# Eight cores of an attention and channel-mixing layer: later squares, paired PV matmuls, mixing one tile behind on four buffers, and own rooms for the last block's rows and weights

### Which function is being tuned?

```python
xn = (x - mean) / sqrt(var + 1e-5) * gamma
q, k, v = xn @ Wq, split(xn @ Wkv)
q, k = rotary(q) / 8, rotary(k) @ W_bilinear      # one 64x64 matrix for each head
attn = softmax(q @ k.T)                           # 2048 x 2048 for each head
y = layernorm(x + (attn @ v) @ Wo)

prev = y moved down by one row, zeros in front
xr = mu_r * y + (1 - mu_r) * prev
xk = mu_k * y + (1 - mu_k) * prev
out = layernorm(y + sigmoid(xr @ W_r.T) * (relu(xk @ W_k.T) ** 2 @ W_v.T))
```

### What does the change do?

- The squares `sq` and norms `n` of query rows stand later in the plan: five jobs into the next block's queries instead of two, and behind longer gaps for the last; the plan counts three steps to a unit for the early jobs instead of 2.75.
- Where no other job falls into a group of four units, the four PVs and their sums are split in pairs around the second pair of scores.
- `mix` makes the two mixed tiles of a channel tile after the copies of the next one, with four `YTB` buffers instead of two.
- The last block's residual rows get four buffers of their own and are loaded during the block before; four of its weight tiles go into the space of keys that are no longer needed, three of them during attention; its last three loads wait for the stores of the block before; the first residual of each row tile waits for that tile's store alone.
- The last attention block's scaling runs on VectorE instead of GpSimd.

The diff, cut to its core:

```diff
@@ -114,10 +114,6 @@
                 8: [("n", "k", 2 * g + 1), ("sq", "q0", g)],
                 11: [("n", "q0", g)], 13: [("nd", g)]}
-    def row_guard(nt):
-        return {2: [("sq", "q", 2 * nt)], 4: [("n", "q", 2 * nt), ("sq", "q", 2 * nt + 1)],
-                6: [("n", "q", 2 * nt + 1)], 8: [("nd", NQD + nt - 1)]}
-
     start += quad(0) + weave(quad(1), guard(0))
     for g in range(2, NQD):
         extra = guard(g - 1)
@@ -127,24 +123,26 @@
     extra[4] = [("ch", NQD - 2)]
     extra[16] = [("ch", NQD - 1)]
     first += weave([("v", tt, 1) for tt in range(NTC)], extra)
+    items = {}
     for nt in range(1, NNT):
-        items = []
+        items[nt] = []
         for qd in range(NQD):
             it = ITEMS.index(("q", qd, nt))
-            items += [("e", it), ("o", it)]
-        extra = row_guard(nt - 1) if nt > 1 else {}
-        if nt > 2:
-            extra[7] = [("ch", NQD + nt - 3)]
-        first += weave(items, extra)
-    first += [("gap", 3.0), ("sq", "q", 6), ("gap", 1.0), ("n", "q", 6), ("sq", "q", 7),
-              ("gap", 1.0), ("n", "q", 7), ("ch", NQD + 1), ("nd", NQD + 2), ("ffn",)]
+            items[nt] += [("e", it), ("o", it)]
+    first += items[1]
+    first += weave(items[2], {5: [("sq", "q", 2)], 7: [("n", "q", 2), ("sq", "q", 3)]})
+    first += weave(items[3], {1: [("n", "q", 3)], 2: [("nd", NQD)], 5: [("sq", "q", 4)],
+                              7: [("n", "q", 4), ("sq", "q", 5)]})
+    first += [("gap", 2.0), ("n", "q", 5), ("ch", NQD), ("nd", NQD + 1),
+              ("gap", 6.0), ("sq", "q", 6), ("gap", 2.0), ("n", "q", 6), ("sq", "q", 7),
+              ("gap", 2.0), ("n", "q", 7), ("ch", NQD + 1), ("nd", NQD + 2), ("ffn",)]
     def ffn(j, gaps):
         jobs = [("wo", j, h, tt) for h in range(2) for tt in range(4)]
         jobs += [("gap", 3.0 * gaps), ("ln2", j), ("gap", 4.0 * gaps)]
         if j == 0:
             jobs.append(("ch", NQD + 2))
-        jobs += [("t", j, ch) for ch in range(NCH)]
+        jobs += [("t", j, ch) for ch in range(NCH)] + [("td", j)]
         jobs += [("gap", 2.0 * gaps)]
         jobs += [("k", j, dm) for dm in range(NCH)]
         jobs += [("gap", 2.0 * gaps)]
@@ -171,7 +169,7 @@
     if job[0] == "t":
         return 1.0
-    return 2.75 if job[0] in ("v", "e", "o", "n") else 3.0
+    return 3.0 if job[0] in ("v", "e", "o", "n") else 3.0
 def _advance(now, job):
@@ -286,10 +284,15 @@
     XR = A("XR", [128, 4096], BF16, offset=155648)
     Y = A("Y", [128, 4096], F32, offset=163840)
     YTB = [A(f"YTB{i}", [128, 520], F32, offset=180224 + 2080 * i) for i in range(2)]
+    YTB += [A(f"YTB{i}", [128, 520], F32, offset=188480 + 2080 * (i - 2)) for i in range(2, 4)]
     TMIX = [A(f"TMIX{i}", [128, 512], F32, offset=184384 + 2048 * i) for i in range(2)]
     GATE = [A(f"GATE{i}", [128, 512], F32, offset=188480 + 2048 * i) for i in range(2)]
     GV = [A(f"GV{i}", [128, 512], F32, offset=192576 + 2048 * i) for i in range(2)]
     XRES = [A(f"XRES{i}", [128, 512], F32, offset=196672 + 2048 * i) for i in range(4)]
+
+    WL = [A(f"WL{i}", [128, 4096], BF16, offset=65536 + 8192 * i) for i in range(4)]
+    XRES += [A(f"XRES{i}", [128, 512], F32, offset=147456 + 2048 * (i - 4))
+             for i in range(4, 8)]
     OST = A("OST", [128, 512], F32, offset=204864)
     RCP = A("RCP", [128, 256], F32, offset=206912)
@@ -334,7 +337,13 @@
             return WVB[:, 512 * cc:512 * cc + 512]
         return cs(QT, cc, 3)
+
+    LAST_LOADS = {26: (WL[0], 416), 27: (WL[1], 448), 28: (WL[2], 480), 29: (WF[2], 0),
+                  30: (WF[3], 0), 31: (WL[3], NU)}
+
     def weight_tile(i):
+        if i in LAST_LOADS:
+            return LAST_LOADS[i][0]
         return WO[i] if i < 2 else WF[i % 4]
     def ytile(tt, h=None):
...
@@ -469,9 +480,13 @@
                         load_residual(i)
                 elif kind == "wo":
                     i = INDEX[job]
-                    if i + 4 < 8 * NNT:
+                    if i + 4 < 28:
                         y.wait_ge(o_ev, i + 1)
                         load_residual(i + 4)
+                elif kind == "r" and job[1:] == (NNT - 2, 0, 0):
+                    y.wait_ge(k_mm, 8 * (NNT - 1))
+                    for i in range(28, 32):
+                        load_residual(i)
                 elif kind == "w" and job[2] == 1 and job[3] >= 2:
                     store(job[1], job[3] - 2)
                 elif kind == "ln3":
...
@@ -496,6 +512,12 @@
             def load_wf(i):
                 src = (wo_h, wo_h, wkf_h, wkf_h, wr_h, wvf_h, wr_h, wvf_h)[i % 8]
                 half = (0, 1, 0, 1, 0, 0, 1, 1)[i % 8]
+                if i in LAST_LOADS:
+                    tile, units = LAST_LOADS[i]
+                    if units > 0:
+                        g.wait_ge(f_qk, units)
+                    g.dma_start(out=tile[:], in_=src[half]).then_inc(s_wl[i], 16)
+                    return
                 g.dma_start(out=weight_tile(i)[:], in_=src[half]).then_inc(
                     s_wo[i] if i < 2 else s_wf[i % 4], 16)
...
@@ -601,8 +623,17 @@
                         deviation(16 + 8 * j + 4 + tt)
                     if tt == 3 and j + 1 < NNT:
                         g.wait_ge(w_mm, INDEX[job] + 1)
-                        load_wf(8 * j + 8 + 2 * h)
-                        load_wf(8 * j + 9 + 2 * h)
+                        if h == 0 or j + 2 < NNT:
+                            load_wf(8 * j + 8 + 2 * h)
+                            load_wf(8 * j + 9 + 2 * h)
+                elif kind == "ln3" and job[1] == NNT - 2:
+                    for tt in range(4):
+                        g.wait_ge(s_out[tt], 16 * (NNT - 1))
+                    for i in (29, 30, 31):
+                        load_wf(i)
+
+
+            LATE_LOADS = {LAST_LOADS[i][1] + 4: i for i in (26, 27, 28)}
             def scale(blk):
                 g.wait_ge(f_sp, 8 * blk + 8)
@@ -623,9 +654,10 @@
                     on(job)
                 if u % NTC == 4 and u >= NTC:
                     scale(u // NTC - 1)
+                if u in LATE_LOADS:
+                    load_wf(LATE_LOADS[u])
                 for job in AT_GROUP[u + 2]:
                     on(job)
-            scale(NBLK - 1)
             for job in LATE + AFTER:
                 on(job)
@@ -669,9 +701,9 @@
                 elif kind == "t":
                     i = INDEX[job]
                     s.wait_ge(t_mm, i + 1)
-                    if i >= 2:
-                        s.wait_ge(t_d, 2 * i - 2)
-                    s.copy(out=YTB[i % 2][:, 1:513], in_=bank(job)).then_inc(t_ev, 1)
+                    if i >= 4:
+                        s.wait_ge(t_d, 2 * i - 6)
+                    s.copy(out=YTB[i % 4][:, 1:513], in_=bank(job)).then_inc(t_ev, 1)
                 elif kind == "wo" and job[1] == NNT - 1 and job[2] == 1:
                     normalise(16 + 8 * job[1] + job[3], job[3])
                 elif kind == "w" and job[1] == NNT - 1 and job[2] == 1 and job[3] > 0:
@@ -847,13 +879,17 @@
                     i = INDEX[job]
                     s = 16 + 8 * j + tt
                     v.wait_ge(o_mm, i + 1)
-                    v.wait_ge(s_xr[i % 4], 16 * (i // 4 + 1))
-                    if i % 8 == 0:
-                        if j == 0:
-                            v.wait_ge(c_po, 2 * NI)
-                        else:
-                            v.wait_ge(s_out, 64 * j)
-                    v.tensor_tensor(out=ytile(tt, h), in0=bank(job), in1=XRES[i % 4][:],
+                    if i < 28:
+                        xr = XRES[i % 4]
+                        v.wait_ge(s_xr[i % 4], 16 * (i // 4 + 1))
+                    else:
+                        xr = XRES[i - 24]
+                        v.wait_ge(s_xr[i - 24], 16)
+                    if i == 0:
+                        v.wait_ge(c_po, 2 * NI)
+                    if h == 0 and j > 0:
+                        v.wait_ge(s_out[tt], 16 * j)
+                    v.tensor_tensor(out=ytile(tt, h), in0=bank(job), in1=xr[:],
                                     op=ALU.add).then_inc(o_ev, 1)
                     if h == 1 and tt > 0 and j < NNT - 1:
                         normalise(s - 1, tt - 1)
@@ -866,24 +902,19 @@
                 elif kind == "t":
                     _, j, ch = job
                     i = INDEX[job]
-                    yt = YTB[i % 2]
+                    yt = YTB[i % 4]
                     if i == 0:
                         v.wait_ge(t_p0, 1)
-                    if i >= 2:
-                        v.wait_ge(t_d, 2 * i - 2)
+                    if i >= 4:
+                        v.wait_ge(t_d, 2 * i - 6)
                     v.tensor_copy(out=yt[:, 0:1], in_=PRV[:, ch:ch + 1]).then_inc(t_c0, 1)
+                    if ch > 0:
+                        mix(j, ch - 1)
                     v.wait_ge(t_ev, i + 1)
                     v.wait_ge(t_c0, i + 1)
                     v.tensor_copy(out=PRV[:, ch:ch + 1], in_=yt[:, 512:513]).then_inc(t_p0, 1)
```

(60 more changed lines are left out.)

### What does the profiler show before the change?

How to read it: one execution, slowest core, us unless ns; L and a number is a source line. 1 busy time by engine, 2 the same in 40 slices (tenths; PEclk the granted TensorE clock), 3 DMA queues, 4 the chain that set the end, 5 groups by cost and what they waited for, 6 DMA issues and landing times.

```text
span 1022.2 us, 20100 instructions; the slowest of 8 cores (1004.2 to 1022.2 us)
## 1 busy us (share of the span) xinstructions
PE 846.7 (83%) x6181; PEld 345.7 (34%) x6272; DVE 520.4 (51%) x1005; ACT 655.0 (64%) x695; POOL 290.4 (28%) x384
## 2 busy tenths in 40 slices
PE   3789998899977769769997986999898699983694
PEld 2463333333322213323332332333233333331341
DVE  3655674424466434664455456445545643564543
ACT  3542436788745657878888777788867778851112
POOL 6424564002323310433013123311302331042331
PEclk9979999999989968999999988999898999997797
DMA  8991200000303152502245440224535022436142
GB/s 212 292 199 14 51 20 15 3 3 13 70 26 73 29 105 68 125 1 42 43 83 138 87 107 1 42 43 84 137 77 119 1 42 43 84 106 145 38 83 83
DMA packets 24907, 75.33 MB, mean 74 GB/s; under 512 B 5352, under 2 KB 10856, under 8 KB 20072
## 3 DMA queue, kind: packets, MB, share of 16 engines
q0 software_dynamic: 9536, 48.50, 24.7%
q1 hardware_dynamic: 15272, 25.54, 8.0%
HBM read 101.55 MB, written 8.39 MB: 108 GB/s over the span
## 4 chain that ended last, share of the span: by engine, by line
PE 58%; issue 12%; DVE 9%; POOL 6%; DMA 5%; ACT 5%; SPq 3%; another core or an unknown queue 1%; DVEq 0%; POOLq 0%; ACTq 0%
PE psO L1191 11%; PE psA L1168 6%; PE psL L1201 6%; PE psB L1168 5%; PE psG L1126 4%; PE psF L1138 4%; ACT PB L704 3%; SPq L452 3%; POOL TMIX L596 3%; PE psG L1115 2%; PE psF L1015 2%; DMA QT<-EO 2%; PE psG L1015 2%; DVE BNS L732 2%; PE psF L1115 2%
## 5 line engine op out<-in xcount | busy, mean ns | idle before, releaser
L704 ACT ACTIVATE PB<-psA,CVEC 128x1024 bf16<-128x1024 f32 x256 | 285.5, 1115 | 162.4 <-PE psA L1168 159.6
L704 ACT ACTIVATE PB<-psB,CVEC 128x1024 bf16<-128x1024 f32 x256 | 284.1, 1110 | 0.0
L1191 PE MATMUL psO<-PB,VT 128*64 128x512 bf16 x1024 | 148.0, 413 | 4.5 <-DVE OST L923 3.7
L1168 PE MATMUL psA<-QT,KTT 64*128 64x512 bf16 x512 | 103.5, 400 | 37.1 <-ACT PB L704 32.8
L1168 PE MATMUL psB<-QT,KTT 64*128 64x512 bf16 x512 | 102.8, 394 | 24.9 <-ACT PB L704 24.0
L547 POOL TENSOR_TENSOR EO<-TROT,TROT 128x512 bf16<-128x512 f32 x64 | 80.2, 1273 | 112.2 <-DVE TROT L802 98.0
L609 POOL TENSOR_TENSOR QT<-OST,RSP 128x512 bf16<-128x512 f32 x32 | 41.9, 1309 | 243.7 <-DVE RSP L934 239.5
L1201 PE MATMUL psL<-PB,ONES 128*32 128x256 bf16 x2048 | 85.1, 290 | 0.0
L934 DVE COPY RSP<-RCP 32x256 f32<-32x256 f32 x256 | 75.2, 294 | 8.0
L1191 PEld LDWEIGHTS psO<-PB,VT 128*64 128x64 bf16 x1024 | 51.4, 114 | 68.6 <-issue 46.3
L1168 PEld LDWEIGHTS psA<-QT,KTT 64*128 64x128 bf16 x512 | 25.7, 93 | 136.9 <-issue 136.9
(11 more groups left out here) (251 smaller groups left out, 1177.1 us busy)
## 6 DMA issues: line engine op xcount, KB each, us to landing
XTL<-xres POOLq DMA_DIRECT2D x16, 512.0 KB, 14.8
XRES<-xres SPq DMA_DIRECT2D x32, 256.0 KB, 4.0
WF<-wkf POOLq DMA_DIRECT2D x8, 1024.0 KB, 10.8
WF<-wr POOLq DMA_DIRECT2D x8, 1024.0 KB, 9.9
WF<-wvf POOLq DMA_DIRECT2D x8, 1024.0 KB, 8.6
out<-Y SPq DMA_DIRECT2D x16, 512.0 KB, 2.7
WF<-wo POOLq DMA_DIRECT2D x6, 1024.0 KB, 10.5
TAB<-tab SPq DMA_DIRECT2D x4, 1024.0 KB, 20.2
```

The costliest lines, as they stand in the source:

```text
L704: s.activation(out=PB[u % (2 * NPV)][:], in_=SBANK[u % 2][:], func=AF.Exp, scale=f32(0.125), bias=CVEC[:, blk:blk + 1]).then_inc(f_exp, 1)
L1168: ins = t.matmul(SBANK[u % 2][:, 512 * hh:512 * hh + 512], KTT[64 * hh:64 * hh + 64, 2048 * pr + 128 * kc:2048 * pr + 128 * kc + 128], QT[ ...
L1191: t.matmul(PSO[64 * hh:64 * hh + 64, :], VT[:, lo:lo + 64], PB[u % (2 * NPV)][:, 512 * hh:512 * hh + 512], start=(kc == 0), stop=(kc == NT ...
```

### How long did it take before?

| what | before |
|---|---|
| time, median of 3 runs | 1026.48 us |
| time of the profiled execution | 1023.79 us |
| its span on the slowest core (core 2; all cores 1004.2 to 1022.2) | 1022.2 us |
| mean granted TensorE clock of that core (all cores 0.929 to 0.947) | 0.929 |
| TensorE matmuls busy | 846.7 us (83%) |
| ScalarE busy | 655.0 us (64%) |
| VectorE busy | 520.4 us (51%) |
| GpSimd (POOL) busy | 290.4 us (28%) |
| 512 exponentials (L704), each 1.11 us | 569.6 us |

### Did it help?

New time over old: 0.9523, so faster.

The changed kernel takes 975.92 us, the median of eight runs (972.62 to 978.09). The kernel before took 1024.34 us in eight runs beside it. The ratio is 0.9523, with a 95% interval of 0.9506 to 0.9541: 48.4 us are gone.

What follows compares the result with a forecast made beforehand. TensorE was taken to bound the attention loop, from about 190 to 903 us, with the loss in stalls. Terms 14 + 10 + 10 + 6 + 1 + 3 = 44 us, of which 38 were kept: 988 us, between 971 and 1007.

Steps and rivals of the forecast that it cites:

- paired matmuls with the values (PVs): Attention running without other work: scores wait behind four PVs and their sums; splitting them gives 10 us over some nine groups.
- mixing a tile behind, four buffers: Tail: a tile every about 2.0 us instead of 2.82, 6 us; three earlier blocks: ScalarE not held up, 6 us, half counted.
- rooms for the last block's rows and weights: Last block's first residuals: early rows and weights remove waits for stores and residual tiles; 10 us of the 21 counted.
- later squares: Attention loop: VectorE, in order, waits for rows still being copied, stalling TensorE three times; 17 us removable, 14 counted.
- last scaling on VectorE: Last attention block: moving its scaling to VectorE gives 1 us.
- discount for the slowest core: Whole kernel: other cores stall at other moments and the slowest decides, so 38 us are kept of 44.
- The tail's waits: Last block's chain: first residual waits 11.11 us for stores, then 9.92 us for its second four residual tiles.
- The way to the other side: Attention: denser loop's clock falls 0.93 to 0.90, costing 27 us, waits moving to score rows 15 us: about 1030; slower 0.03.

### Why was the prediction right in its direction and range, and where its sum was off?

The forecast was 988 us (971 to 1007), a gain of 38 us; the measured gain is 48.4 us, to 975.9 us. What the change is made of, each by the kernel with that part alone taken back:

| part | forecast | measured | by the ratios to the kernel before |
|---|---|---|---|
| paired matmuls with the values (PVs) | 10 us | 16.1 us | 17.0 us |
| mixing a tile behind, four buffers | 9 us (3 in attention, 6 in the tail) | 13.2 us (7.7 in attention, 5.4 in the tail) | 14.8 us |
| rooms for the last block's rows and weights | 10 us | 11.6 us | 13.7 us |
| later squares | 14 us | 14.9 us | 15.8 us |
| three steps of early work to a unit | not in the sum | -10.7 us with the former squares, -10.1 us with the later ones | -10.6 and -7.9 us |
| last scaling on VectorE | 1 us | not run alone | |
| discount for the slowest core | -6 us | none | |

Putting back squares and rate together costs 4.1 us (5.2 by the ratios), so the four parts that were run add to 16.1 + 13.2 + 11.6 + 4.1 = 45.0 of 48.4 us, or by the ratios to 50.7 of 48.9 us. The parts make up the gain within what the comparison can tell; what the scaling gives does not show in it.

**The main cause.** Waits that stood between TensorE and ScalarE, or ahead of both, became shorter, and the clock rose with it; the work is the same. On the cores with all matmuls recorded TensorE's idle time fell from 163.3 to 129.6 us in the median and its busy time from 852.2 to 841.7 us. The largest single share is the pairing, that is, four matmuls with the values and their sums in place of eight in one piece ahead of the next scores. With it taken out the kernel took 991.97 us instead of 975.92, and the time is lost in the few stretches in which attention has nothing beside it: there a group of four units took 4.67 us at the full clock without pairing, and up to 6.5 us when the lower level was granted, and takes 4.0 us with it. ScalarE, which stood idle in each such group (1.74 us in one), runs through.

**A term that was too small: the pairing.** I counted 10 us, about 1 us for each of nine groups, the clock included, without a row for the time of a group. The reading that the scores wait behind the PVs was right. The size was low. With pairing a group is bound by ScalarE alone, at 1.0 us an exponential, and at the full clock this saves 0.65 us of 4.67: some 5 us in nine groups. The larger part is the clock. Without pairing 51 of 72 such groups, over the eight cores, saw the lower of the clock's two levels (1.2 GHz); with it none did. That is some 8 us more in these groups, and most of the rest in the groups right behind them. In the stretch from 380 to 390 us of the kernel before TensorE was granted 0.51, that is, the lower level nearly all the time, and in the changed kernel 1.00 from 370 us on, though it is busy only 7.85 of 10 us there. The Trainium skill tells of the like in "TensorE: Matmul & The Clock Gate", section "HAM oscillation — how this bites in real kernels": in a matmul loop that waits for a DMA at each tile the clock falls during the wait, and the next tile starts slow. The trace agrees for the long stall of 350 to 360 us in the kernel before (2.31 us busy): the clock of the next two stretches of 10 us was 0.67. Without pairing it fell too, though on core 2 no pause of TensorE in the two groups ahead of the fall was longer than 1.20 us; why it did so in some groups and not in others, no run here shows.

**The step that missed most: the sum left out the rate of early work.** The prediction spoke of the squares alone and passed over the line that puts three steps instead of 2.75 beside each unit. With that line alone set back the kernel took 965.84 us, 10.1 us less than as changed. This hid the gain of the later squares: with the whole former plan (squares and rate) the time was 980.1 us, only 4.1 us more, which looked as if squares did nothing; with the former squares at the new rate it was 990.8 us. The forecast's total came near the measured gain in part because this loss of 10 us, which it did not see, stood against terms that it had too low and a discount that was not due; that is luck. The end of the eighth attention block misled in the same way, with 367.3 us before and 368.2 us after.

**The squares: right in mechanism and size.** The forecast was that VectorE, in order, waits for copied rows and holds up TensorE. With the squares alone at their former places three of them waited 24.3 us for rows, and the kernel took 14.9 us more; 14 were counted. At 2.75 steps the same difference was 14.2 us.

**The mixing: right in the tail, half of it missed in attention.** In the tail (all behind the last attention block) 2.0 us a tile were forecast and 2.22 measured; 6 us were forecast and 5.4 measured, since the engines now work at the same time, and their operations last longer there: VectorE's second mix of a tile took 1.52 us in the median of the tail instead of 0.75, and POOL's difference 1.35 instead of 1.04 us. The Trainium skill, in "GPSIMD Engine Reference", section "1. Specifications", says that GpSimd's way to SBUF is shared with VectorE, and that VectorE operations with two SBUF inputs contend for it. The mixes have two such inputs, and the trace agrees, with 1.52 against 0.75 us. In attention I counted 6 us, for ScalarE held up behind a buffer, and halved them; with the former mixing put back the cost there was 7.7 us, in three lots of 1.5 to 4.2 us. The halving, for which no reason was given, was the error.

**The tail's waits: right, with one loose reading.** Of transfers of 11.11 us (a store) and 9.92 us (residual rows) in the chain I took half to be hidden by the last scaling and the output matmuls, 10 us. The forecast called the 11.11 us what the first residual waits; VectorE waited 5.9 us of them, and 4.9 us for the rows. With the residual rows, weights and stores handled as before the kernel took 987.54 us, 11.6 us more, with waits of VectorE of 6.6 us for a store and 7.4 us for residual rows. In the kernel before the last stores, which SyncE issues, and the weights of the last block, which GpSimd issues, moved at the same time. That they share the engines is what the Trainium skill says in "DMA: Bandwidth & Descriptors", section "Issuing engines are not separate DMA queues". This case agrees: in the kernel before the first three of these stores landed in 2.7 to 2.8 us, and the fourth, issued at 912.71 us beside weight loads of 1 MB issued at 911.93 and 912.76 us, took 11.11 us. In the changed kernel, whose loads wait for the stores, the fourth took 3.0 us.

**The discount for the slowest core: wrong.** I took 6 us off, since cores stall at other moments. The median span fell by 43.1 us and the slowest by 46.7 us: the cores came closer together (1004.2 to 1022.2 us before, 968.2 to 975.5 after). That the stalls now removed were what they differed in is likely and not shown. The way to the other side, a lower clock through denser work, did not come from the pairing: the slowest core's mean clock rose from 0.929 to 0.955. Beside the denser early work it was lower, 0.94 to 0.97 between 182 and 240 us, against 1.00 with 2.75 steps.

**Still open.** Why three steps to a unit cost 8 to 11 us is shown only in part: TensorE waits 4.1 us instead of 1.5 for value copies of ScalarE, and fewer matmuls are done at a slightly lower clock (406 at 0.97 against 451 at 1.00 between 182 and 240 us, core 2), but no run parted these. Pairing costs 4.8 us by the end of the eighth attention block before it gains, and why is not shown. The lag of the mixing and its four buffers were not run one by one, nor the early residual rows, the early weights and the late loads; and the last scaling was not run alone.

### What carries over to other kernels?

In a loop where one engine feeds another through two buffers, keep the feeder's other work in pieces shorter than the buffers last: the same 24 matmuls in two halves brought a group of four units from 4.67 us, or up to 6.5 where the clock fell, to 4.0 us. An instruction on an in-order engine that waits for a DMA stands too early in the program: all behind it pay, and TensorE paid once more in the clock (0.74 behind such a stall). A change of several parts should be run with each part taken back alone: a plan whose net effect was 4 us held a gain of 15 us and a loss of 10 us, and taking out the loss gave the fastest kernel of this study.

### What did the runs show of the hardware that was not expected?

TensorE kept the full clock in the paired stretches though it was busy for only 7.85 of 10 us (core 5, 370 to 380 us), while behind a single stall, with the squares at their former places, it was granted 0.74 in a stretch in which it was busy 8.56 of 10 us: the sum of the idle time does not tell the clock. Nor does the pattern of a group alone: unpaired groups ran at the full clock or fell to the lower level with the same matmuls in the same order. With the mixing pipelined, VectorE and GpSimd read their fp32 tiles at the same time, and both operations last longer. The second mix of a tile (L956, 128x512) in the tail, core 5 (duration in ns, min/median/max):

```profile
L956 DVE SCALAR_TENSOR_TENSOR XR<-TMIX,MURC,YTB x8: 739/1518/1519, 909.6 to 924.4; 128x512 bf16<-128x512 f32 x8
```

With the former mixing the same operation took 746 ns in the median, at most 748. GpSimd's difference took 1347 ns in the median of the same stretch against 1036 ns in the kernel before. The first tile shows it the other way round: there the first mix stood beside GpSimd's difference and took 1.43 us, and the second, beside none, 0.74 us. How near the tile's pace would come to the 2.0 us that were forecast without this, no run shows.
